# Cross-attention: where the score scale is applied, and how the negated row maximum is made

**Profiler page.** One profiled execution on the slowest core, in us unless ns is written; L12 is line 12 of the kernel. 1 busy time (PEld: TensorE's weight loads), 2 busy tenths in 40 slices (PEclk: granted clock), 3 DMA queues, 4 the chain that ended last, 5 costly groups with the idle time before them and its releaser, 6 DMA issues.

```text
span 1024.4 us, 15822 instructions
## 1 busy us (share of the span) xinstructions
PE 1014.0 (99%) x5624; PEld 851.1 (83%) x5624; DVE 641.5 (63%) x1304; ACT 524.3 (51%) x1591; POOL 387.2 (38%) x369
## 2 busy tenths in 40 slices
PE   9999999999999999999999999999999999999997
PEld 7777777777888888888888888888888888899996
DVE  7888888887435655556555556555547568645654
ACT  6766666666524645445554445554437456522211
POOL 4544544444233433324433224433216446412110
PEclk9999999999999999999999999999999999999999
DMA  9310011105652221202212103111112133000000
GB/s 344 110 42 22 21 42 42 42 21 144 182 162 58 67 68 43 85 29 61 73 42 73 62 21 93 42 54 61 62 42 83 42 103 99 27 21 20 20 21 21
DMA packets 70250, 68.38 MB, mean 67 GB/s; under 512 B 4001, under 2 KB 54177, under 8 KB 70177
## 3 DMA queue, kind: packets, MB, share of 16 engines
q1 hardware_dynamic: 70176, 67.43, 21.2%
HBM read 48.55 MB, written 18.87 MB: 66 GB/s over the span
## 4 chain that ended last, share of the span: by engine, by line
PE 94%; DVE 4%; issue 1%; ACT 1%; POOL 0%; POOLq 0%; DVEq 0%
PE bank L223 27%; PE bank L225 26%; PE bank L224 26%; PE bank L1020 5%; PE bank L760 3%; PE bank L722 1%; PE bank L726 1%; DVE b_nb L1631 1%; PE bank L732 1%; PE bank L729 1%; PE bank L850 1%; DVE Kbdl L1482 0%; DVE b_max L1628 0%; DVE PTl L1383 0%; PE bank L675 0%
## 5 line engine op out<-in xcount | busy, mean ns | idle before, releaser
L577 POOL TENSOR_TENSOR Pb<-Pb,b_rec 128x512 f32<-128x512 f32 x128 | 133.7, 1044 | 349.6 <-DVE b_rec L1635 348.6
L1628 DVE TENSOR_REDUCE b_max<-bank 128x2 f32<-128x512 f32 x128 | 87.8, 686 | 82.7 <-PE bank L225 82.6
L1120 ACT ACTIVATE PTh<-bank 128x512 fp32r<-128x512 f32 x128 | 76.3, 596 | 115.5 <-PE bank L1020 115.0
L1263 ACT ACTIVATE Pb<-bank,b_nb 128x256 f32<-128x256 f32 x256 | 119.3, 475 | 14.7 <-DVE b_nb L1631 14.7
L1177 ACT ACTIVATE Pa<-bank,a_nb 128x128 f32<-128x128 f32 x256 | 90.8, 369 | 45.5 <-DVE a_nb L1507 44.7
L223 PE MATMUL bank<-WOh,Oh 128*128 128x512 f32 x256 | 110.6, 432 | 0.2
L539 POOL TENSOR_TENSOR Pa<-Pa,a_rec 128x512 f32<-128x512 f32 x64 | 68.2, 1066 | 102.0 <-DVE a_rec L1513 101.5
L223 PE MATMUL bank<-XTh,WQh 128*128 128x512 f32 x256 | 101.6, 397 | 0.0
L225 PE MATMUL bank<-WOh,Ol 128*128 128x512 f32 x256 | 100.9, 394 | 0.0
L224 PE MATMUL bank<-WOl,Oh 128*128 128x512 f32 x256 | 100.4, 392 | 0.0
L225 PE MATMUL bank<-XTh,WQl 128*128 128x512 f32 x256 | 100.0, 390 | 0.0
(11 more groups left out here) (231 smaller groups left out, 2687.8 us busy)
## 6 DMA issues: line engine op xcount, KB each, us to landing
kv_scratch<-KVst SPq DMA_DIRECT2D x64, 256.0 KB, 2.9
KV<-kv_scratch SPq DMA_DIRECT2D x32, 512.0 KB, 3.4
raw<-in_L_xattn_Wo_dram SPq DMA_DIRECT2D x32, 256.0 KB, 3.2
raw<-in_L_xattn_Wq_dram SPq DMA_DIRECT2D x24, 256.0 KB, 4.0
cx<-in_ctx_dram SPq DMA_DIRECT2D x8, 256.0 KB, 9.1
raw_first<-in_L_xattn_Wq_dram SPq DMA_DIRECT2D x8, 256.0 KB, 4.6
raw<-in_L_ffn_up_w_dram SPq DMA_DIRECT2D x8, 256.0 KB, 4.1
raw<-in_L_ffn_down_w_dram SPq DMA_DIRECT2D x8, 256.0 KB, 2.7
```

Of the source, the lines that this page charges most:

```text
L577: gp.tensor_tensor(pk, pk, b_rec[:, k % 4, :].unsqueeze(2).to_broadcast([P, 2, KEYS]), ALU.mult).then_inc(b_g_norm, 1)
L1120: return act.activation(dst, src, ACT.Copy)
L1263: op = act.activation(Pb[:, k % 4, h, :], bank[k % 3][:, h * KEYS:(h + 1) * KEYS], ACT.Exp, bias=b_nb[:, k % 4, h:h + 1], scale=X_SCALE, a ...
L1628: dve.tensor_reduce(b_max[:, k % 4, :], bank[k % 3][:].rearrange("p (h k) -> p h k", h=2), AX.X, ALU.max).then_inc(b_v_mx, 1)
```

**Starting point.**

| | us |
|---|---|
| median of 3 runs (1027.10 to 1027.48) | 1027.14 |
| the profiled execution | 1026.12 |
| its span, first to last instruction | 1024.40 |
| busy in the span: TensorE | 1014.0 |
| VectorE | 641.5 |
| ScalarE | 524.3 |
| GpSimd | 387.2 |

**Computes.**

```python
q = (latents @ Wq).reshape(b, q_len, N_KV_HEADS, N_GROUPS, HEAD_DIM)      # 4 key heads, 8 query heads each, 128 wide
k = (hidden_states @ Wk)...                                                # 256 keys: 128 of the context, 128 latents
v = (hidden_states @ Wv)...
scale = 1.0 / math.sqrt(HEAD_DIM)
scores = jnp.einsum('bqhgd,bkhd->bhgqk', q, k) * scale
attn = jax.nn.softmax(scores.astype(jnp.float32), axis=-1)
out = jnp.einsum('bhgqk,bkhd->bqhgd', attn, v)
return out.reshape(b, q_len, N_HEADS * HEAD_DIM) @ Wo
```

**Patch.** Three things change in the cross attention. The queries get the factor `X_SCALE` (one over the root of 128) where they leave their bank: ScalarE's copy into `Qh` becomes an activation Copy with that scale, and VectorE's `Ql` becomes a scalar_tensor_tensor that multiplies the bank by `X_SCALE` and subtracts `Qh`. The scores are so scaled when they are made, and the exponential has `scale=1.0`. The maximum over the keys is taken with its sign turned (`negate=True`) and written to `b_nb`; the tile `b_max`, the multiply and the semaphore `b_v_mx` with the wait on it go. The change's name also tells of tiles that are turned between the down products; the diff has no line for that.

```diff
@@ -175,7 +175,6 @@
         PTl = sb("PTl", "PT", 4, [2, D], F32R)
         raw = sb("raw", "ST", 0, [4, D])
         raw_first = sb("raw_first", "WO", 0, [XG, D])
-        b_max = sb("b_max", "F", 8, [4, 2])
         b_nb = sb("b_nb", "F", 8.0625, [4, 2])
         b_sum = sb("b_sum", "F", 8.125, [4, 2])
         b_rec = sb("b_rec", "F", 8.1875, [4, 2])
@@ -250,8 +249,8 @@
             "b_pe_q", "b_pe_s", "b_pe_pt", "b_pe_pv", "b_pe_wo"))
         b_a_w, b_a_q, b_a_exp, b_a_pt, b_a_o = (sem(n) for n in (
             "b_a_w", "b_a_q", "b_a_exp", "b_a_pt", "b_a_o"))
-        b_v_mx, b_v_nb, b_v_rec, b_v_pt, b_v_q, b_v_o, b_v_x = (sem(n) for n in (
-            "b_v_mx", "b_v_nb", "b_v_rec", "b_v_pt", "b_v_q", "b_v_o", "b_v_x"))
+        b_v_nb, b_v_rec, b_v_pt, b_v_q, b_v_o, b_v_x = (sem(n) for n in (
+            "b_v_nb", "b_v_rec", "b_v_pt", "b_v_q", "b_v_o", "b_v_x"))
         b_g_w, b_g_norm = sem("b_g_w"), sem("b_g_norm")
 
         ld_ex, c_a_e, c_v_e = sem("ld_ex"), sem("c_a_e"), sem("c_v_e")
@@ -1261,13 +1260,14 @@
                 act.wait_ge(b_v_nb, DUOS * g + k + 1)
                 for h in range(2):
                     op = act.activation(Pb[:, k % 4, h, :], bank[k % 3][:, h * KEYS:(h + 1) * KEYS], ACT.Exp,
-                                        bias=b_nb[:, k % 4, h:h + 1], scale=X_SCALE,
+                                        bias=b_nb[:, k % 4, h:h + 1], scale=1.0,
                                         accum_out=b_sum[:, k % 4, h:h + 1])
                 op.then_inc(b_a_exp, 1)
 
             def queries(n, head, half, bk=6):
                 act.wait_ge(b_pe_q, n + 1)
-                hi(query_cells(Qh, head, half), bank[bk][:].rearrange("p (b n) -> p b n", b=HALF)).then_inc(b_a_q, 1)
+                act.activation(query_cells(Qh, head, half), bank[bk][:].rearrange("p (b n) -> p b n", b=HALF),
+                               ACT.Copy, scale=X_SCALE).then_inc(b_a_q, 1)
 
 
             for n in range(4):
@@ -1625,10 +1625,9 @@
 
             def maxima_b(g, k):
                 dve.wait_ge(b_pe_s, DUOS * g + k + 1)
-                dve.tensor_reduce(b_max[:, k % 4, :], bank[k % 3][:].rearrange("p (h k) -> p h k", h=2), AX.X,
-                                  ALU.max).then_inc(b_v_mx, 1)
-                dve.wait_ge(b_v_mx, DUOS * g + k + 1)
-                dve.tensor_scalar(b_nb[:, k % 4, :], b_max[:, k % 4, :], -X_SCALE, None, ALU.mult).then_inc(b_v_nb, 1)
+
+                dve.tensor_reduce(b_nb[:, k % 4, :], bank[k % 3][:].rearrange("p (h k) -> p h k", h=2), AX.X,
+                                  ALU.max, negate=True).then_inc(b_v_nb, 1)
 
             def reciprocals(g, k):
                 dve.wait_ge(b_a_exp, DUOS * g + k + 1)
@@ -1636,8 +1635,10 @@
 
             def queries(n, head, half, bk=6):
                 dve.wait_ge(b_a_q, n + 1)
-                lo(query_cells(Ql, head, half), bank[bk][:].rearrange("p (b n) -> p b n", b=HALF),
-                   query_cells(Qh, head, half)).then_inc(b_v_q, 1)
+                dve.scalar_tensor_tensor(out=query_cells(Ql, head, half),
+                                         in0=bank[bk][:].rearrange("p (b n) -> p b n", b=HALF), scalar=X_SCALE,
+                                         in1=f32(query_cells(Qh, head, half)), op0=ALU.mult,
+                                         op1=ALU.subtract).then_inc(b_v_q, 1)
 
             def residual(g, b):
```

**Predicted.** TensorE's own matmuls bound the kernel, so only its waits count: 1.17 + 0.23 + 1.35 = 2.75 us regained, scaling and negation 0, 1027.14 - 2.75 = 1024.39 us (predicted 1024.4). Range 1023.2 to 1026.5 us.

**Effect.** New time over old: 0.9974, so close to no change.

The changed kernel takes 1024.55 us (median of 13 runs, 1023.83 to 1025.44) where the kernel before takes 1027.24 (13 runs, 1026.72 to 1027.90): a ratio of 0.9974, with a 95% interval of 0.9965 to 0.9982. That is 2.7 us less, and clear of noise, though the interval's weaker end (0.18% faster) lies just inside the 0.2% that the prediction took as the limit.

What follows compares the result with a forecast made beforehand.

Steps and rivals of the forecast that it cites:

- the seven: Places in the four groups where the first `outputs` product waited for `PTl` behind `b_nb`; removing these waits gains 2.75 us.
- the eighth: Wait for `PTl` at 882.5 us: stays, since `PTl` starts at once behind `PTh` and `b_nb` did not hold it.
- The cause of the stall: At group 1's second step GpSimd's weight split holds the multiply `b_nb` 1.27 us, so `PTl` starts 0.88 us late.
- Rival A: TensorE's busy time is right: only 1.20 us to regain from 325 to 890 us, time at least 1025.9 us; chance 0.17.
- Rival B: GpSimd holds up whatever VectorE starts beside it, so `PTl` waits as before: no gain, 1027.1 us; chance 0.08.
- Rival C: TensorE without pauses gets a lower clock from 325 to 890 us: at 0.99, 1030.1 us; chance 0.04.
- The price of the scaled queries: Scaling in `Qh` and `Ql` costs 0; both doubled would cost 0.47 us at each of four places, 1.9 us.
- The cover of the queries: At each group's second step, slack before TensorE wants the bank `Ql` reads: 0.23 us becomes 0.82, enough for either doubling alone.
- the upper bound of the range: 1026.5 us; the forecast's own was 1026.3, with up to 1.9 us lost to the two unknown prices of scaling.
- An earlier `b_nb` there: At the other 56 of 64 `outputs` products no wait for `PTl` is shown, so an earlier `b_nb` gains TensorE nothing.
- Nothing ahead of it: Sign in the profile: the stretch from 325 to 890 us shortens by 2.75 us, nothing ahead of or behind it does.

Runs made afterwards that it cites:

- the second reduction: Changed kernel, but the reduction writes `b_max` and a second, negating two-element tensor_reduce makes `b_nb` in the multiply's place; 1024.49 us, 0.9972.

**Why the prediction was right, and where a step of it missed.**

- *The bound and the sum.* Forecast 2.75 us, 1024.4; measured 2.7 us, 1024.55, and 2.8 us in the groups. The reading of TensorE's steps from start to start gave the size place by place: the seven give back 0.24, three times 0.40 and three times 0.46 us, where 0.23, 0.39 and 0.45 were added up. The seven stalls went and the eighth stayed, as worked out from `PTh` and `PTl` there.
- *The cause of the stall.* The multiply held up by GpSimd, in front of `PTl` in VectorE's order: put back, it costs all of the gain; replaced by a reduction, nothing. The queueing is shown by both, and the hold by the bars of GpSimd behind which all 32 long multiplies end. What the prediction says of instructions with only one operand in SBUF holds, by the section that it names of the Trainium skill's "SBUF — State Buffer", "Who interferes with whom", only outside the two-port modes; the multiply itself reads one tensor from SBUF and was held up, to 1316 ns.
- *Rival A, busy time as read* would have allowed 1.20 us; the time fell by more than twice that, while TensorE's idle time in the stretch fell by 1.0 us (1.20 to 0.19), so the bars do hide lost time. *Rival B* falls with the timeline after, where `PTl` runs beside GpSimd's bar unhindered, and with the second reduction. *Rival C* falls with the granted clock of 1.00 in the stretch.
- *The price of the scaled queries*, taken as 0 between bounds of a doubling: none that the rows can tell (692 ns and 600 scaled, and the same unscaled with the negated reduction alone).
- *The cover of the queries* is the step that missed. "The only ones near TensorE's path are those of each group's second step" is wrong. Those have 0.94 us of cover (0.82 forecast), but around the start of group 0 there is less, 0.32 us at most at its second step, where the scores wait for the eighth head's queries. The doubling of `Ql`, which the text let pass for free, costs TensorE 0.84 us there; a doubled `Qh` was not run. The forecast did not hang on it, since nothing was doubled; the upper bound of the range did.
- *"An earlier `b_nb` there moves exponentials and normalisation forward, for which TensorE does not wait"* held as far as it went, that is for an earlier one. A later one costs 12 us.
- *"Nothing ahead of it"* was too strict: one profiled execution starts up to 2.2 us earlier or later than another, and a span alone would have shown half of the gain.

**What to carry to other kernels.**

A tiny instruction can cost more than its mean says: look at the longest of its kind and at what stands behind it in its engine's queue, since here 2.7 us of 1027 came from seven of 128 multiplies, while 41 us of VectorE's work went. Count an engine's lost time by the steps between starts, against an undisturbed run of the same instructions. Where such an instruction can't be dropped, another kind of instruction for the same arithmetic can be as good, while one moved further back in the queue can be worse than one left in place.

**What was not expected of the hardware.**

A 128x2 multiply that started well inside one of GpSimd's bars lasted until 0.02 to 0.03 us behind its end, up to 1320 ns, and a reduction of the same two elements in the same place never over 158. The landing of the first large transfer differed between profiles by 2.0 us (6.4 to 8.4), which is near the size of the whole effect.
